# A transformer layer on Strassen products: sums begun in PSUM, two products placed behind the next quad, down-weight Hadamards moved to the gate/up stage

## The edit

TensorE now runs M3 and M4 of quad n, then M7 and M6 of quad n-1, then M5, M1 and M2 of quad n. The sums that all results share are put into the PSUM banks by VectorE ("w" into bank 2, and C12 and C21 made in PSUM from a copy of bank 2 that ScalarE takes), and the last products accumulate on top of them, so every result ends in PSUM; three VectorE combinations a quad (from six) and one more ScalarE copy remain. In the token set the loaded tiles are now 3, 4, 1 and 0, and each is loaded after its last reader. The side Hadamard products of the down weights run from quad 52 on, two a quad; their bf16 results go to a DRAM tensor wr and come back one job at a time as a 1 MB block, from which wider instructions make the weight operands. The rows for the z passes (zx, zin) have two buffers each and are loaded two ahead. Accumulators have three buffers; x, s, accumulators and output are moved as whole blocks of a quad, x and s with two buffers, and the output is written over x. All four partial sums of a down quad are now added by VectorE, in place of two by VectorE and two by GpSimd.

```diff
...
-STEPS = [(0, 3, 0, True), (1, 4, 1, True), (2, 2, 2, True), (3, 1, 0, False),
-         (4, 0, 1, False), (5, 6, 2, False), (6, 5, 3, True)]
-BUILT = {0: 2, 1: 4, 2: 6, 5: 8, 6: 10}
-WSUMS = [(2, 0, 3, False), (3, 0, 1, False), (4, 2, 3, False), (5, 1, 3, True), (6, 2, 0, True)]
+M3, M4, M1, M5, M2, M7, M6 = range(7)
+PRODUCT = {M3: (0, 3, 0), M4: (1, 4, 1), M1: (2, 2, 2), M5: (3, 1, 0), M2: (4, 0, 1), M7: (5, 6, 2), M6: (6, 5, 3)}
+ORDER = ((M3, 0), (M4, 0), (M7, 1), (M6, 1), (M5, 0), (M1, 0), (M2, 0))
+WSUMS = ((3, 0, 1, False), (2, 0, 3, False), (4, 2, 3, False), (5, 1, 3, True), (6, 2, 0, True))
+WNEED = {3: 4, 2: 5, 4: 6, 5: 9, 6: 10}
...
+S2_QUAD = 52
...
+def slots(n):
+    return [(p, n - back) for p, back in ORDER if 0 <= n - back < NQ and (n < NQ or back)]
...
     for i in range(64):
         plan[(4 + i // 2, (1, 4)[i % 2])] = ("z1", i)
-        plan[(13 + i // 2, (2, 5)[i % 2])] = ("z2", i)
+        plan[(14 + i // 2, (3, 6)[i % 2])] = ("z2", i)
     h = 0
     for n in range(2 * J_UG, 2 * J_WO):
         if kind(n) == "u":
-            for s in (1, 2, 4, 5):
-                plan[(n + 1, s)] = ("h1", h)
+            for m, s in ((n + 1, 4), (n + 1, 5), (n + 2, 0), (n + 2, 1)):
+                plan[(m, s)] = ("h1", h)
                 h += 1
-    for j in range(J_D, NJ):
-        n = 4 * (j // 2) - 3 + 2 * (j % 2)
-        for i, (m, s) in enumerate([(n, 0), (n, 1), (n, 2), (n, 3), (n, 5), (n, 6), (n + 1, 0), (n + 1, 1)]):
-            plan[(m, s)] = ("s2", 8 * (j - J_D) + i)
+    for i in range(256):
+        plan[(S2_QUAD + i // 2, (2, 6)[i % 2])] = ("s2", i)
     return plan
...
+        def wait_raw_free(e, j, u):
+            e.wait_ge(s_ws.h, 10 * j + 8 + 2 * u)
             e.wait_ge(s_wc.h, 4 * j + 2 * u + 2)
...
+                    wait_raw_free(e, j - 1, u)
                 e.dma_start(raw[u][:], wj_d[j, u]).then_inc(s_raw[u].h, 16)
+            def load_ready(j):
+                i = j - J_D
+                if i < 2:
+                    wait_raw_free(e, J_D - 1, i)
+                else:
+                    wait_raw_free(e, j - 2, 1)
+                if i == 0:
+                    for k in range(2):
+                        e.wait_ge(s_wrs[k].h, 16 * 64)
+                e.dma_start(raw[i % 2][:].bitcast(BF16), wr_d[i]).then_inc(s_wr[i % 2].h, 16)
...
+            def store_wr(i):
+                jd, r = divmod(i, 4)
+                e.wait_ge(s_s2e.h, 2 * i + 2)
+                e.dma_start(wr_d[jd][:, r * 1024:(r + 1) * 1024], s2o[i % 2][:]).then_inc(s_wrs[i % 2].h, 16)
...
             def store_acc(n):
-                if part(n) == 0:
-                    e.wait_ge(s_c11.h, n + 1)
...
             def load_acc(n):
-                if part(n - 2) < 3:
-                    e.wait_ge(s_pst[n % 2].h, 16 * PREV_STORES[n - 2])
-                if part(n) < 3:
-                    e.dma_start(prev[n % 2], acc_d[n % 16]).then_inc(s_pl[n % 2].h, 16)
-                    return
-                for t, (p, o) in enumerate(FINAL):
...
+            def load_x_block(n):
+                m = fin(n)
+                if m == 1:
+                    e.wait_ge(s_pst[2].h, 16 * STORES[n - 2])
+                if m >= 2:
+                    e.wait_ge(s_po[m % 2].h, 16 * (m // 2))
+                elif m == 0:
+                    for i in range(2):
+                        e.wait_ge(s_wrs[i].h, 16 * 64)
+                e.dma_start(xl[m % 2], xb_d[block(n)]).then_inc(s_xl[m % 2].h, 16)
+            def load_s_block(n):
+                m = fin(n)
+                if m >= 2:
+                    e.wait_ge(s_gm.h, 4 * (m - 2) + 4)
+                elif m == 0:
                     for i in range(2):
...
-            def load_b(f, h):
-                last = 2 * FIRST[f] - 3 + 2 * h
-                if f <= 2:
-                    src = lambda c, half: (z_d if f == 1 else ctx_d)[h, c, half]
-                else:
-                    src = lambda c, half: y_d[h, c][:, (f - 3) * 8192 + half * 4096:(f - 3) * 8192 + (half + 1) * 4096]
-                for b, half, c, step in ((1, 1, 1, 3), (0, 0, 0, 4), (6, 1, 0, 5), (5, 0, 1, 6)):
-                    e.wait_ge(s_mm.h, 7 * last + step + 1)
-                    e.dma_start(b5d[:, b, h].rearrange("p k t -> p (k t)"), src(c, half)).then_inc(s_bl[(b, h)].h, 16)
+                e.dma_start(sl[m % 2][:], s_d[block(n)]).then_inc(s_sl[m % 2].h, 16)
+            def store_out(n):
+                m = fin(n)
+                e.wait_ge(s_fo.h, 4 * m + 4)
+                e.dma_start(out_d[block(n)], xl[m % 2]).then_inc(s_po[m % 2].h, 16)
+            def load_b(n, b):
+                for f in range(1, 7):
+                    for h in range(2):
+                        last = 2 * FIRST[f] - 3 + 2 * h
+                        if n != last:
+                            continue
+                        half, c, p = {3: (0, 1, M3), 4: (1, 0, M4), 1: (1, 1, M5), 0: (0, 0, M2)}[b]
+                        if b == 3:
+                            if f == 1:
+                                for i in range(2):
+                                    e.wait_ge(s_zos[i].h, 16 * 16 * (h + 1))
+                            elif f == 2:
+                                for i in range(3):
+                                    e.wait_ge(s_ctxd[i].h, 16 * (64 // 3 + (i < 64 % 3)))
+                            elif f == 3:
+                                for i in range(2):
+                                    e.wait_ge(s_ys[i].h, 64 * 32)
+                        if f <= 2:
+                            src = (z_d if f == 1 else ctx_d)[h, c, half]
+                        else:
+                            src = y_d[h, c][:, (f - 3) * 8192 + half * 4096:(f - 3) * 8192 + (half + 1) * 4096]
+                        wait_mm(e, n, p)
+                        e.dma_start(b5d[:, b, h].rearrange("p k t -> p (k t)"), src).then_inc(s_bl[(b, h)].h, 16)
             for i in range(16):
                 load_x(i)
...
-            def load_wd(j, u):
+            def wsum_ready(j):
                 if not J_D <= j < NJ:
                     return
-                i = j - J_D
-                if i >= 1:
-                    e.wait_ge(s_s2m.h, 8 * (i - 1) + 4 * u + 4)
-                elif u == 0:
+                e.wait_ge(s_wr[j % 2].h, 16 * ((j - J_D) // 2 + 1))
+                for w, a, b, sub in WSUMS:
+                    wait_mm(e, last_quad(j - 2), {3: M5, 2: M1, 4: M2, 5: M7, 6: M6}[w])
+                    s_ws.inc(e.tensor_tensor(wring[j % 2][:, w * 1024:(w + 1) * 1024].rearrange("p (u x) -> p u x", u=2),
+                                             rawd[j % 2][:, :, a], rawd[j % 2][:, :, b],
+                                             op=ALU.subtract if sub else ALU.add), 2)
+            def load_wd(i):
+                if not 0 <= i < 128:
+                    return
+                jd, r = divmod(i, 4)
+                if i == 0:
                     for k in range(2):
-                        e.wait_ge(s_ys[k].h, 16 * 31)
-                e.dma_start(wbf[u][:], wd_d[i, u]).then_inc(s_wb[u].h, 16)
...
-                        wait_done(e, 12, n - 1)
-                    elif s == 3:
-                        e.wait_ge(s_m3.h, n + 1)
-                    elif s == 4:
-                        e.wait_ge(s_w.h, n + 1)
-                    elif s == 5:
-                        e.wait_ge(s_v.h, n + 1)
-                    elif s == 6 and n >= 1:
-                        e.wait_ge(s_r.h, n)
-                        wait_done(e, 21, n - 1)
+                    elif w >= 2:
+                        e.wait_ge(s_ws.h, 10 * j + (WNEED if j < J_D else WNEED_D)[w])
+                if n in (0, 2):
+                    if p == M3:
+                        e.wait_ge(s_b0.h, 4 * (h + 1))
+                    elif p == M4:
+                        e.wait_ge(s_b2.h, 8 * (h + 1) - 1)
+                    elif p == M1:
+                        e.wait_ge(s_b2.h, 8 * (h + 1))
+                    elif p == M7:
+                        e.wait_ge(s_b0e.h, 4 * h + 2)
+                    elif p == M6:
+                        e.wait_ge(s_b0e.h, 4 * h + 4)
+                elif n - 2 * h in FIRST_QUAD:
+                    f = FIRST_QUAD[n - 2 * h]
+                    if p in (M3, M4, M1):
+                        e.wait_ge(s_bb.h, 20 * (f - 1) + 10 * h + {M3: 6, M4: 8, M1: 10}[p])
+            for n in range(NQ + 1):
+                for s, (p, q) in enumerate(slots(n)):
+                    wait_operands(p, q)
+                    if p == M3:
+                        wait_done(e, 11, q - 2)
+                    elif p == M4:
+                        wait_done(e, 22, q - 2)
+                    elif p == M7:
+                        e.wait_ge(s_c11.h, q + 1)
+                    elif p == M6:
+                        e.wait_ge(s_c22.h, q + 1)
+                    elif p == M5:
+                        e.wait_ge(s_m3.h, q + 1)
+                    else:
+                        e.wait_ge(s_w.h, q + 1)
```

(201 more changed lines are left out.)

502 lines of the change are left out of this document (240 added, 262 removed), and 4 rows, old and new, of the table BUILD.

## The program it belongs to

```python
x = L0_attn_x                                     # (8, 2048, 2048) f32, one batch entry per core
xn = layernorm(x)
q = xn @ Wq.T + bq; k = xn @ Wk.T + bk; v = xn @ Wv.T + bv
phi_q = elu(q) + 1; phi_k = elu(k) + 1            # 16 heads of 128
context = phi_q * cumsum(phi_k * v, axis=1) * 128 ** -0.5
s = context @ Wo.T + bo
z = fwht(xn * SU_ug) / 64                         # Hadamard transform over 2048
up = z @ W_up.T * (Wscale_ug[:8192] * 64); gate = z @ W_gate.T * (Wscale_ug[8192:] * 64)
y = fwht(silu(gate) * up * SU_dp) / 64            # Hadamard transform over 8192
g = silu(y @ W_down.T * (Wscale_dp * 64))
return x + s * g
```

## Baseline

| | |
|---|---|
| time, median of 3 runs | 3680.85 us (3678.64 to 3979.97) |
| the profiled execution: span of its slowest core (2) | 3693.7 us |
| spans of its eight cores | 3637.4 to 3693.7 us |
| mean granted TensorE clock, core 2 | 0.963 of full speed |
| busy: TensorE / VectorE / GpSimd / ScalarE | 91% / 56% / 52% / 35% |
| main matmuls (L642, 128x512 bf16) | 14336, 384 ns each, pipelined |
| DMA, last stretch (3400 to 3694 us) | 0.90 busy, 220 GB/s |
| DMA, gate/up (1400 to 2000 us) | 0.32 busy, 106 GB/s |

### Its profile

The page is one execution under the profiler, slowest core; times in us unless marked ns, Lnnn a source line. Parts: engine busy times, 40 slices in busy tenths (PEclk is TensorE's granted clock), DMA queues, the critical chain, the costliest instruction groups (busy, mean ns, idle before and its releaser), DMA issues.

```text
span 3693.7 us, 53314 instructions; the slowest of 8 cores (3637.4 to 3693.7 us)
## 1 busy us (share of the span) xinstructions
PE 3364.1 (91%) x15296; PEld 1505.9 (41%) x15296; DVE 2052.7 (56%) x2655; ACT 1278.3 (35%) x2143; POOL 1920.9 (52%) x1465
## 2 busy tenths in 40 slices
PE   2788888898999999999999999999999999897876
PEld 2333333333444444444444444444434344343332
DVE  6777666668444444454454444464353644645866
ACT  5343434333333333333333332333334222232332
POOL 4645353545455554445554445555555475775543
PEclk6899999999999999999999999999999999998988
DMA  6345655444233233233333323354554767768998
GB/s 219 108 139 142 172 160 174 137 147 155 97 115 115 99 113 100 96 109 115 106 106 103 103 98 115 115 175 139 154 149 116 220 196 222 218 197 253 211 220 223
DMA packets 194679, 549.02 MB, mean 149 GB/s; under 512 B 19552, under 2 KB 114016, under 8 KB 150880
## 3 DMA queue, kind: packets, MB, share of 16 engines
q1 hardware_dynamic: 162880, 490.80, 41.0%
q0 software_dynamic: 9216, 33.56, 5.4%
q10 hardware_dynamic: 22304, 21.26, 2.7%
HBM read 432.29 MB, written 146.80 MB: 157 GB/s over the span
## 4 chain that ended last, share of the span: by engine, by line
PE 70%; DMA 11%; DVE 8%; issue 6%; ACT 2%; POOL 2%; SPq 1%; DVEq 0%; ACTq 0%; POOLq 0%
PE ps L642 67%; DMA zin<-z 3%; DMA out<-f 3%; DMA bset<-y 2%; DVE bset L892 2%; PE ps_s L591 1%; DMA f<-acc 1%; PE ps_s L596 1%; POOL wring L499 1%; ACT re L673 1%; DVE stats L992 1%; DVE re L914 1%; DVE f L926 1%; DVE sl L971 1%; DVE stg L1068 1%
## 5 line engine op out<-in xcount | busy, mean ns | idle before, releaser
L642 PE MATMUL ps<-bset,wring 128*128 128x512 bf16 x14336 | 3267.9, 384 | 121.4 <-DVE bset L892 36.3
L499 POOL TENSOR_TENSOR wring<-raw 128x512 bf16<-128x512 f32 x1280 | 1717.1, 1372 | 1321.5 <-PE ps L642 1167.7
L642 PEld LDWEIGHTS ps<-bset,wring 128*128 128x128 bf16 x14336 | 1413.4, 99 | 1875.0 <-issue 245.9
L1044 DVE TENSOR_TENSOR stg<-ps,stg 128x512 f32<-128x512 f32 x256 | 176.7, 690 | 598.7 <-PE ps L642 572.0
L831 ACT COPY stg<-ps 128x512 f32<-128x512 f32 x256 | 149.5, 584 | 941.8 <-PE ps L642 941.8
L786 ACT CAST wring<-raw 128x512 bf16<-128x512 f32 x512 | 289.2, 619 | 202.2 <-DMA raw<-wj 183.3
L1073 DVE TENSOR_TENSOR stg<-stg,ps 128x512 f32<-128x512 f32 x256 | 175.0, 684 | 183.8 <-PE ps L642 183.7
L1057 DVE TENSOR_TENSOR stg<-ps,stg 128x512 f32<-128x512 f32 x256 | 175.9, 687 | 177.5 <-PE ps L642 173.4
L521 POOL TENSOR_TENSOR f<-f,stg 128x512 f32<-128x512 f32 x96 | 128.2, 1345 | 269.4 <-DVE stg L1082 194.0
L1089 DVE TENSOR_TENSOR stg<-ps,stg 128x512 f32<-128x512 f32 x240 | 165.2, 688 | 162.7 <-PE ps L642 162.6
L1068 DVE TENSOR_TENSOR stg<-stg,ps 128x512 f32<-128x512 f32 x256 | 174.6, 682 | 129.5 <-PE ps L642 124.6
(11 more groups left out here) (70 smaller groups left out, 1414.3 us busy)
## 6 DMA issues: line engine op xcount, KB each, us to landing
raw<-wj SPq DMA_DIRECT2D x192, 1024.0 KB, 5.7
acc<-f SPq DMA_DIRECT2D x48, 1024.0 KB, 7.4
y<-yst SPq DMA_DIRECT2D x256, 128.0 KB, 2.2
wbf<-wd POOLq DMA_DIRECT2D x64, 512.0 KB, 9.8
bset<-y SPq DMA_DIRECT2D x32, 1024.0 KB, 13.1
f<-acc SPq DMA_DIRECT2D x32, 1024.0 KB, 6.0
z<-zhl SPq DMA_DIRECT2D x64, 256.0 KB, 4.1
zin<-z ACTq DMA_DIRECT2D x64, 256.0 KB, 4.6
```

The costliest lines, as they stand in the source:

```text
L499: s_ws.inc(e.tensor_tensor(wring[j % 2][:, w * 1024 + u * 512:w * 1024 + (u + 1) * 512], raw[u][:, a * 512:(a + 1) * 512], raw[u][:, b * 5 ...
L642: ins = e.matmul(bank(n, role)[:], wring[j % 2][:, w * 1024 + k * 128:w * 1024 + (k + 1) * 128], b5d[:, b, h, k, :], start=(first and k == ...
L1044: s_w.inc(e.tensor_tensor(mw[n % 2], bank(n, 1)[:], mw[n % 2], op=ALU.add))
```

## Forecast, written ahead of the run

The prediction took TensorE to bound the kernel, with only its losses to be won: 55 + 20 + 45 + 60 - 3 = 177 us, giving about 3503 us. It forecast 3500 us, with a range of 3430 to 3585 us.

## Measured

Change in run time: -4.8%.

| | before | after |
|---|---|---|
| times that are compared, us | 3680.85, 3678.64 | 3514.26, 3518.66 |
| profiled execution, span of its slowest core | 3693.7 (core 2) | 3512.5 (core 5) |
| mean granted TensorE clock on that core | 0.963 | 0.992 |

The ratio is 0.9519, with a 95% interval of 0.9453 to 0.9586: 4.8% faster. The median of all four times after is 3592.83 us, 8 us above the forecast range, because in two of them (3667.00 and 3986.32 us) one die ran at a lower clock; they are left out here, and where every execution of a run was so disturbed, the median span of the other die's four cores is compared, which for the changed kernel is 3500.3 us.

What follows compares the result with a forecast made beforehand.

Steps and rivals of the forecast that it cites:

- The z stretch: z stretch: loading zin two ahead hides most waits and combinations get slack; 55 of 79 lost us won.
- Every combination now has about three products of slack: Product order, claimed beside the z stretch's loads: about three products of slack per combination; no size of its own.
- should stay at TensorE's pace: Gate/up: takes 256 more products and 60 GB/s more on an idle DMA, without losing TensorE's pace.
- The strongest counter-case, late loads of wd: Gate/up: 128 late wd loads hold TensorE 1.5 us each, 190 us, about 3695 us; within 2% 0.06, slower 0.03.
- The down parts: Down stage: earlier tile loads, weights prepared long before and a third accumulator return 45 of 64 us.
- Two buffers and block transfers free: Last stretch: they free SyncE's queue, 99.9 us behind output stores; 60 of 104 us won, a large last store returns 3.
- Transfers will bound it: Last stretch: about 4 MB a quad in an ideal 12 us needs over 330 GB/s against 220, limiting the gain to 60 us.

## Afterwards

### Why the prediction was right in its total and wrong in steps of it

**The total.** 3500 us was forecast, in 3430 to 3585; the compared executions took 3514.26 and 3518.66 us, 4.8% below the kernel before (ratio 0.9519, 0.9453 to 0.9586), and the median of all four executions, 3592.83 us, lies 8 us above the range. Direction and size were right, but that the total came so near is partly luck: gate/up was put at no loss and lost 26 us, and the first stage won 26 us more than was forecast.

**The main cause.** TensorE bounds the kernel and had waits between its products; the change took most of them away. Two stages carry it: start, k/v/q and z became 100.6 us shorter (97.7 by the mean of the eight cores), and the down stage 111 us (96) apart from 52 us of products that moved away from it. Gate/up gave 26 us (20) back. The rows of z requested two ahead make about half of the first stage's gain: with one ahead the stage is 53.4 us longer on the slowest core and 39 us on the mean, and TensorE waits 48.6 us for them. The other half, 47 us (59), is what is left of the stage's gain. It goes with the sums in PSUM and the later M7 and M6: TensorE waited 40.4 us for combinations in SBUF in the kernel before, and 56.0 us with those rows' transfers left out, and after the change it waits 4.4 us for the combination that M7 needs. This half was not isolated, because the old combinations were not put back alone.

**The z stretch** (300 to 760 us) was priced at 55 us, for the rows of z and the products' slack together. In the same 460 us TensorE now starts 264 matmuls more, which are 57 us at 0.216 us each: this term was right.

**"Every combination now has about three products of slack"** was given no price of its own, and 20 us stood for all that lay outside the measured stretches. That was too little: the first stage won 100.6 us, where 55 + 20 were forecast. The slack is also what makes the sums in PSUM pay. With M7 and M6 run at the end of their own quad the kernel took 3817 us, 303 us more, even with ScalarE's copy and VectorE's combination moved forward in their programs, and 4084 us without that; 210 of the 303 us lay in the first stage. There a combination of 0.7 us started 4.5 us after the product it followed, as VectorE had the last quad's results in front of it.

**Gate/up "should stay at TensorE's pace": this step failed.** Corrected for the moved products the stage is 26 us longer (79.4 less 53; 20 by the mean). Without the Hadamard products, their loads, casts and stores it took 1602.7 us, against 1588.0 before the change, with 18.3 us of waits for weight casts and no other wait. These casts were not late for want of a loaded block: in that run none of them waited for a load. They stand last in ScalarE's order in the quad before they are needed, behind the copy that the sums in PSUM need, and end about 0.6 us after TensorE is ready for them, 31 times. That putting them earlier would bring the 15 us back was not tried. The other 12 us (7) come with the Hadamards, beside which TensorE waits 13.5 us for ScalarE's evacuation of y. The prediction looked at the DMA's share (forecast 60 GB/s more, measured 142 against 106 GB/s, at 0.55 busy) and at TensorE's work, and not at ScalarE's order. The strongest counter-case, late loads of wd, did not occur: no wait of TensorE names them.

**The down parts.** 45 us were forecast for parts 1 to 3, and 57 for part 4. Measured, apart from the products that moved, are 57 and 54 us (50 and 45 by the mean). So the terms were near, 102 us against 111 (96). Their reasons were only partly right. Late Hadamards were taken for one of the losses; but leaving them out of the kernel before, weights loaded as f32 from another queue, saved 15 us of 3681 although 55 us of work went, and TensorE's waits after 2480 us rose from 122.7 to 158.3 us, for weight casts, accumulators and tiles. Three parts were tried. Weights ready as bf16 blocks instead of f32 halves are worth 43 us (both kernels without the Hadamards); whole blocks instead of four pieces for x, s, accumulator and output in the last part, 24 to 28 us; the third accumulator, 14 to 25 us. If they add, they are 81 to 96 of the 111 us; VectorE's additions in place of GpSimd's and the earlier loads of token tiles were not tried.

**"Two buffers and block transfers free" SyncE's queue: this did not happen.** In the down stage the queue still stands 86.2 us behind output stores, 108.5 before. What fell is what reaches TensorE: its waits in the last 294 us were 62.1 us, and in the last part of the changed kernel they are 22.5.

**"Transfers will bound it".** The last part went from 220 to 291 GB/s, with 4.0 MB a quad as forecast, 0.84 busy, and TensorE at 186.62 of 219 us and a clock of 0.97 (0.87 before, when it idled more). Transfers bound it still in part: no wait of TensorE there names one, but VectorE waits 8.5 us for loads of x, the chain of work that ended last runs over output stores and loads of x for 31% of the part, and smaller transfers cost 24 to 28 us there.

### What to carry to other kernels

Where an engine with a fixed program order makes something that TensorE needs, count its wait from the end of the producer to the start of the instruction, with all that stands ahead of it, and put that many products in between. Here 0.7 us of work started 4.5 us after its producer's end, and the kernel with one product in between in place of three took 303 us more. Do not expect a stage with several waits to be freed by removing the longest: try the removal with the work left out first, and look where the waits go. When an instruction is added to an engine that also prepares operands, here ScalarE's copy ahead of the weight casts, look how far each operand's last instruction stands ahead of its first use, and not only at the shares of the engines and of the DMA.

### What the runs showed of the hardware

VectorE's multiplication for y (128x512, f32 in, bf16 out) took, before the change, with one operand in PSUM and then with both in SBUF (min/median/max):

```profile
L939 DVE SCALAR_TENSOR_TENSOR ut<-ps,cols_s,f x128: 734/743/747, 896.2 to 2483.4; 128x512 bf16<-128x512 f32 x128
L939 DVE SCALAR_TENSOR_TENSOR ut<-stg,cols_s,f x128: 734/1118/4052, 903.0 to 2489.7; 128x512 bf16<-128x512 f32 x128
```

The same operation on the same shape took up to 4052 ns with both operands in SBUF. Held one by one against GpSimd's instructions in the trace: 43 of these 128 met none of its sums and took 734 to 744 ns, 85 overlapped one, and 80 of those took over 800 ns. Of the 128 with an operand in PSUM 64 overlapped one too, and none took more than 747 ns. In the changed kernel, with all results left in PSUM, it takes 732 to 752 ns every time. The Trainium skill, page "SBUF — State Buffer", section "Who interferes with whom", says that a VectorE instruction with two SBUF inputs contends with a GpSimd instruction that reads SBUF, and that one with at most one SBUF input does not, outside the 2-port modes. These rows agree. The page before has the 128 with both in SBUF at 166.0 us in all, 1297 ns each; at the 747 ns of the changed kernel they would be 96 us. By this estimate results left in PSUM saved VectorE 70 us besides the combinations.

With more idling the granted clock in the k/v/q stage was lower: 0.86 to 0.90 of full speed between 140 and 600 us in the two kernels with M7 and M6 in their own quad, where TensorE was busy for 368 to 370 of the 460 us, and 0.99 to 1.00 in the changed kernel, where it was busy for 450. So the 303 us are more than the waits themselves.
